# Aggregation of a graph layer: exact spans in visits of three and two edge tiles, VectorE's node loop written out, and the setup loads in another order

**Profile.** The page is one execution under the profiler, slowest core; times in us unless marked ns, Lnnn a source line. Parts: engine busy times, 40 slices in busy tenths (PEclk is TensorE's granted clock), DMA queues, the critical chain, the costliest instruction groups (busy, mean ns, idle before and its releaser), DMA issues. The chain is left out here.

```text
span 2657.5 us, 53246 instructions
## 1 busy us (share of the span) xinstructions
PE 2448.4 (92%) x12032; PEld 1387.5 (52%) x12033; DVE 1613.6 (61%) x4099; ACT 910.5 (34%) x1595; POOL 1238.8 (47%) x1258
## 2 busy tenths in 40 slices
PE   3999899999999888999999999999999849999995
PEld 2555566776666422333444444444444437777773
DVE  2555455564322144556666666666666676889986
ACT  0333344442111100001212222333333446777774
POOL 1444530000000277777777665555555214767774
PEclk9999899999999899999999999999999959999998
DMA  4333733331001377777777676666666475777775
GB/s 179 124 129 125 100 113 99 99 99 44 24 24 36 100 205 214 214 213 226 237 244 238 215 219 203 208 203 209 198 191 190 145 265 103 131 127 133 130 131 81
DMA packets 170291, 409.84 MB, mean 154 GB/s; under 512 B 38973, under 2 KB 39005, under 8 KB 169154
## 3 DMA queue, kind: packets, MB, share of 16 engines
q0 software_dynamic: 90512, 280.63, 39.8%
q1 hardware_dynamic: 51298, 76.55, 10.2%
q10 hardware_dynamic: 28368, 51.41, 5.6%
HBM read 339.66 MB, written 68.82 MB: 154 GB/s over the span
## 5 line engine op out<-in xcount | busy, mean ns | idle before, releaser
L1058 POOL DMA_INDIRECT rows<-h_rows,src_col x784 | 782.3, 998 | 477.9 <-PE acc_ps L1166 229.7
L1166 PE MATMUL acc_ps<-rows,W 128*128 x1776 | 836.5, 610 | 56.2 <-DVE W L1264 29.8
L1166 PEld LDWEIGHTS acc_ps<-rows,W 128*128 128x128 f32 x1776 | 310.4, 190 | 522.3 <-issue 521.5
L1264 DVE TENSOR_SCALAR W<-window,dst_col,w_col 128x128 f32<-128x128 f32 x888 | 298.8, 370 | 313.2 <-PE acc_ps L1166 261.2
L1611 POOL DMA_INDIRECT out<-y,token_of x105 | 168.5, 1605 | 115.1 <-issue 46.4
L1097 ACT ACTIVATE a_sd<-a_mv,cst 128x1 f32<-128x1 f32 x49 | 14.4, 295 | 591.8 <-DVE a_mv L1330 591.8
L651 POOL DMA_DIRECT2D alpha_d<-score x1 | 0.6, 573 | 461.6 <-DVE score L969 461.6
L1653 PE MATMUL o_ps<-w,hidT 128*128 x420 | 202.8, 605 | 8.5 <-DVE z L1713 2.7
L1643 PE MATMUL hid_ps<-xsT,w_now 128*128 128x128 f32 x1680 | 206.6, 277 | 0.2 <-issue 0.2
L1643 PEld LDWEIGHTS hid_ps<-xsT,w_now 128*128 128x128 f32 x1680 | 197.6, 193 | 1.0 <-issue 1.0
L775 PEld LDWEIGHTS q_ps<-hxnT,wqkv 128*128 128x128 f32 x1568 | 182.5, 193 | 12.0 <-issue 12.0
(11 more groups left out here) (301 smaller groups left out, 3430.7 us busy)
## 6 DMA issues: line engine op xcount, KB each, us to landing
lo_row<-src_lo SPq DMA_DIRECT2D x98, 256.0 KB, 3.3
xb<-in_x SPq DMA_DIRECT2D x49, 256.0 KB, 2.7
h_rows<-kb SPq DMA_DIRECT2D x49, 256.0 KB
fold_w<-in_x SPq DMA_DIRECT2D x49, 256.0 KB
rows<-h_rows,src_col POOLq DMA_INDIRECT x784, 3.7
a_own<-h_rows ACTq DMA_DIRECT2D x49, 256.0 KB, 3.8
a_xr<-in_x ACTq DMA_DIRECT2D x49, 256.0 KB, 5.2
out<-a_x ACTq DMA_DIRECT2D x49, 256.0 KB, 4.6
```

Source lines behind the costliest of these rows:

```text
L1058: nc.gpsimd.indirect_dma_start(G[:, n % ROWS, :], None, h_rows, bass.IndirectOffsetOnAxis(ap=src_col[:, n:n + 1], axis=0)).then_inc(row_in ...
L1166: nc.tensor.matmul(acc_ps[s][:], W[:, j, :], G[:, ds(row, 1), :].rearrange("p o d -> p (o d)"), start=(opens and j == 0), stop=(j == VT - ...
L1264: nc.vector.tensor_scalar(W[:, j, :], window[:], dst_col[:, ds(at_tile + j, 1)], w_col[:, ds(at_tile + j, 1)], ALU.is_equal, ALU.mult).the ...
```

**Starting point.**

| | us |
|---|---|
| median of 3 runs | 2663.34 (2662.54 to 2670.57) |
| the profiled execution | 2659.24, span 2657.5 |
| PE busy | 2448.4 (92%) |
| DVE busy | 1613.6 (61%) |
| POOL busy | 1238.8 (47%) |
| setup stage, to the first load of x | 0 to 47.4 |
| aggregation, first window to the last tile | about 914 to 2110 |

**Reference program.**

```
xn  = layernorm(x)
x1  = x + gnn(xn, edges) + linear_attention(xn)
out = x1 + mixture_of_experts(layernorm(x1))

gnn:  h = xn @ W.T;  e = leaky_relu((h@a_src)[src] + (h@a_dst)[dst])   # and a self loop per node
      alpha = softmax of e over the edges of one dst
      out   = segment_sum(alpha * h[src], dst) + bias;   gnn = xn + elu(out)
```

**Modification.** Three things change.

1. Spans. Each node tile multiplies as many edge tiles as its span has, at least nine. It has an opening visit of two, then `threes` visits of three and then `twos` visits of two (1 to 3 of them), two `Fori` loops on each engine. W has five slots: three for visits of three, two others for visits of two; the opening visit uses two of the three. In a visit of two VectorE may be at most two products ahead instead of three (the argument `used`). The setup arithmetic packs first tile, threes and twos into one number.
2. VectorE's node loop is written out for each of the 49 node tiles (`laid_out`), only the two loops of visits stay loops. It loads the ranges of four node tiles at once. The `window` of the next node tile is written by `place` right after the last visit, ahead of the tail, and no more in front of the opening visit.
3. Setup. The first two loads are the ones that the edge count needs, then five that the index arithmetic needs, then those of `u` and `wg`; `wqkv` (3 MB) comes last, and each group has a semaphore of its own. TensorE counts edges before it multiplies out `u`. The ranges are written to DRAM and read back in the next stage (with node tiles 3 and 5), and `wg` and `wqkv` are waited for in the next stage.

```diff
@@ setup, SyncE
-  for dst, src in (cst, wg, w_nat, wqkv, avec, temp, src_col, dst_i, lin_i, src_row, dst_row, last_i, last_bc): ... loaded
+  for dst, src in ((last_i, a["last_col"]), (cst[:], a["consts"])):
+      sp.dma_start(dst, src).then_inc(first_in, 16)
+  for dst, src in (lin_i, src_row, dst_i, dst_row, last_bc):
+      sp.dma_start(dst, src).then_inc(loaded, 16)
+  sp.dma_start(avec[:], a["avec"]).then_inc(u_in, 16)
+  sp.dma_start(w_nat[:], a["w_nat"]).then_inc(u_in, 16)
+  sp.dma_start(wg[:], a["wg"]).then_inc(wg_in, 16)
   sp.wait_ge(nothing_ready, 1)
   sp.dma_start(starts_d[0:EP, :]..., nothing).then_inc(zero_out, 16)
+  for dst, src in ((temp[:], a["temp"]), (src_col[:], a["src_col"]), (wqkv[:], a["wqkv"])):
+      sp.dma_start(dst, src).then_inc(wqkv_in, 16)
   sp.wait_ge(ints, 2)
   sp.dma_start(src_lo..., lin_lo[:]).then_inc(saved, 16)
-  sp.wait_ge(ints, 18)
-  sp.dma_start(ranges_d, rout_i[:, 0:2]).then_inc(saved, 16)
-  sp.wait_ge(saved, 32)
-  sp.dma_start(ranges[:], ranges_d...).then_inc(r_loaded, 16)
-  sp.wait_ge(r_loaded, 16)
+  sp.wait_ge(saved, 16)
   sp.wait_ge(zero_out, 16)
@@ setup, VectorE
-  dve.wait_ge(loaded, 208)
+  dve.wait_ge(first_in, 32)
   ... edge count ...
+  dve.wait_ge(loaded, 80)
...
-  step.done(nc.vector.tensor_scalar(rout[:, 3:4], rout[:, 2:3], 2.0, None, ALU.max))
+  # n = max(span, 9); q = round(n/3 - 1); r = n - 3q; threes = q - 4 + r; twos = 5 - r   (in rout, ten small operations)
@@ next stage, SyncE
+  if isinstance(t, int) and t == XR + 1:
+      sp.wait_ge(r_saved, 16)
+      sp.dma_start(ranges[:], ranges_d...).then_inc(r_loaded, 16)
   if isinstance(t, int) and t == XR - 1:
+      sp.dma_start(ranges_d, rout_i[:, 0:2]).then_inc(r_saved, 16)
@@ aggregation, TensorE
-  visit(start, first, s, True)
+  visit(at, first, s, OPEN, True)
...
-  with pe.Fori(start + 1, stop) as v:
-      visit(v, tile_at(v), s, False)
+  with pe.Fori(0, threes) as k:
+      done = pe.snap(k * VT + 2)
+      visit(pe.snap(at + done), tile_behind(pe, first, done, 3), s, THREE)
+  with pe.Fori(0, twos) as k:
+      done = pe.snap(threes * VT + k * 2 + 2)
+      visit(pe.snap(at + done), tile_behind(pe, first, done, 2), s, TWO)
@@ aggregation, VectorE
-  range_of = node_ranges(dve)
+  range_of = node_ranges(dve, 4)
+  def visit(u, at_tile, slots, used, opens=False):
+      n = len(slots)
+      for j, slot in enumerate(slots):
+          if j == 0:
+              hold(dve, summed, u + 1)
+          dve.wait_ge(row_used, u + (j + used))       # used: 1 for OPEN and THREE, 2 for TWO; row_used starts at 3
+          nc.vector.tensor_scalar(W[:, slot, :], window[:], ...).then_inc(w_ready, 1)
+      hold(dve, w_ready, u + n)
+      if opens:
+          nc.vector.memset(w_sum[:, 2, :], 0.0)
+          nc.vector.tensor_copy(w_sum[:, 0:2, :], W[:, slots[0]:slots[0] + n, :]).then_inc(summed, n)
+      else:
+          nc.vector.tensor_tensor(w_sum[:, 0:n, :], w_sum[:, 0:n, :], W[:, slots[0]:slots[0] + n, :], ALU.add).then_inc(summed, n)
-  for now, back, back2, back3 in lagged(dve, NT, 3, 3):
+  for now, back, back2, back3 in laid_out(NT, 3):
       if now:
-          first, start, stop = range_of(t)
-          nc.vector.tensor_scalar(window[:], C["iota_row"], C["tile_start"][:, ds(t, 1)], None, ALU.add).then_inc(window_ready, 1)
+          first, at, threes, twos = range_of(t)
           hold(dve, window_ready, t + 1)
-          visit(start, first, True)
+          visit(at, first, OPEN, 1, True)
...
+          with dve.Fori(0, threes) as k: ... visit(..., THREE, 1)
+          with dve.Fori(0, twos) as k: ... visit(..., TWO, 2)
+          if not isinstance(t, int) or t < NT - 1:
+              place(t + 1)
```

More of the change, by code:

```diff
@@ L110, in tiles, with laid_out @@
     yield n - 1, 0, n // r
+def laid_out(n, depth):
+    for tau in range(n + depth):
+        yield tuple((tau - k, (tau - k) % 2, (tau - k) // 2) if 0 <= tau - k < n else None for k in range(depth + 1))
 def parted(eng, cuts, n=NT):
@@ L236, in gps_layer @@
             wproj_in = sem("wproj_in")
+            rout_i = sb(sc, "rout_i", [NT, 4], I32)
+            first_in, u_in, wg_in, wqkv_in, r_saved, r_loaded = (sem(n) for n in ("first_in", "u_in", "wg_in", "wqkv_in", "range_saved", "range_loaded"))
             pj = ExitStack()
@@ L298, in _ @@
                     def _(pe):
[L299 to L305, removed]
                         pe.wait_ge(tallied, 4)
@@ L500, in _ @@
                                 pe.wait_ge(hb_ready, t + 1)
+                                if isinstance(t, int) and t == 0:
+                                    pe.wait_ge(wg_in, 16)
                                 for c in range(KC):
@@ L554, in of, with tile_behind @@
                         return second.pop()
-                    both = load(t, 1 if isinstance(t, int) else 2)
-                    second.extend(both[1:])
+                    both = load(t, min(some, NT - t) if some > 2 else 1 if isinstance(t, int) else 2)
+                    second.extend(both[:0:-1])
                     return both[0]
                 return of
-            def tile_of(eng, first, start):
-                offset = eng.snap(first - start * VT)
-                return lambda v: nc.s_assert_within(eng.snap((v * VT + offset) & ((1 << AT_BITS) - 1)), 0, ET - VT,
-                                                    skip_runtime_bounds_check_because="a node tile's visits end at most two edge tiles behind the last that is full")
+            def tile_behind(eng, first, n, width):
+                return nc.s_assert_within(eng.snap((first + n) & ((1 << AT_BITS) - 1)), 0, ET - width,
+                                          skip_runtime_bounds_check_because="a node tile's visits end with the edge tile of its last edge")
             normed = [fold_w[:, s, :] for s in (0, 1)]
@@ L1158, in total, with visit @@
                         nc.tensor.matmul(s_ps[:, 0:1], w_total[:], C["ones"], start=True, stop=True).then_inc(s_done, 1)
-                    def visit(v, at_tile, s, opens):
-                        for j in range(VT):
+                    def visit(u, at_tile, s, slots, opens=False):
+                        for j, slot in enumerate(slots):
                             row = pe.snap((at_tile + j) & (ROWS - 1))
                             pe.wait_ge(landed, at_tile + (j + 1))
-                            pe.wait_ge(w_ready, VT * v + j + 1)
-                            nc.tensor.matmul(acc_ps[s][:], W[:, j, :], G[:, ds(row, 1), :].rearrange("p o d -> p (o d)"), start=(opens and j == 0), stop=(j == VT - 1),
+                            pe.wait_ge(w_ready, u + (j + 1))
+                            nc.tensor.matmul(acc_ps[s][:], W[:, slot, :], G[:, ds(row, 1), :].rearrange("p o d -> p (o d)"), start=(opens and j == 0), stop=(j == len(slots) - 1),
                                              skip_group_check=True).then_inc(row_used, 1)
@@ L1298, in _ @@
                             t, s, i = now
-                            tile_at = tile_of(dve, first, start)
-                            with dve.Fori(start + 1, stop) as v:
-                                visit(v, tile_at(v), False)
-                            hold(dve, summed, stop + 1)
+                            with dve.Fori(0, threes) as k:
+                                done = dve.snap(k * VT + 2)
+                                visit(dve.snap(at + done), tile_behind(dve, first, done, 3), THREE, 1)
+                            with dve.Fori(0, twos) as k:
+                                done = dve.snap(threes * VT + k * 2 + 2)
+                                visit(dve.snap(at + done), tile_behind(dve, first, done, 2), TWO, 2)
+                            if not isinstance(t, int) or t < NT - 1:
+                                place(t + 1)
+                            hold(dve, summed, dve.snap(at + threes * VT + twos * 2 + 3))
                             nc.vector.tensor_tensor(w_sum[:, 0, :], w_sum[:, 0, :], w_sum[:, 1, :], ALU.add).then_inc(half_summed, 1)
```

91 lines of the change are left out of this document (50 added, 41 removed).

**After the run.** Run time went down by 1.8%.

The changed kernel takes 2618.3 us (median of 4 runs, 2613.3 to 2622.7) where the kernel before took 2665.6 beside it: ratio 0.982, 95% interval 0.981 to 0.984, which is 47 us less. Its profiled execution took 2618.08, span 2616.3. Against the profiled execution of before (span 2657.5) that is 41 us less, and the stages of the two traces place them. x is fetched 19.1 us earlier, and 14.5 of these are left at the first gather (904.2 to 889.7). From there to the first y product it is 1.1 less, the first nine node tiles behind it take 3.6 less, the forty behind them 21.5 less (760.1 to 738.6, each stretch from first y product to first y product), and the rest of the program 0.4 less.

What follows compares the result with a forecast made beforehand. Gathers were taken to pace the first nine node tiles, TensorE the later forty, loads and small steps the setup. Terms -44 - 16 + 21 + 6 - 18.5 = -51.5 gave 2608 to 2612, taken as 2609; range 2587 to 2638.

Steps and rivals of the forecast that it cites:

- Part 3: Aggregation, visits of two: TensorE stalls at pairs in the last forty node tiles, +21 us, bounds 0 to 48.
- Part 2: VectorE's start of a node tile: fewer range loads, no loop turn, earlier window, -16 us, bounds -25 to -5.
- Part 4: VectorE's node loop written out: constant addresses worth little, instruction fetch in time, 0 us, bound 25 us slower.
- Part 1: Aggregation, fewer products: 51 go in the last forty node tiles, six earlier ones hidden by gathers, -44 us.
- the first visit of the loop +6: Shorter opening visit brings TensorE to the loop earlier: 0.15 us for each of forty node tiles, +6, bounds 0 and 20.
- rival D: VectorE's written-out code: short loops over fetch-block borders fetch anew each turn, +131 us, 2740; with other slower ways 0.03.
- Part 5: Setup: reordered loads let x be fetched at about 29 us instead of 47.4, -18.5 us, bounds -23 to -12.
- Rival A: Visits of two without slack, +48 instead of +21, and openings and fetches +12 instead of +6: 2642 us, chance 0.13.
- rival B: Visits of two cost little, +5 in all, and the load's stall is gone: 2580 us, chance 0.12.
- ten-product node tiles: Sign in the aggregation: they take 15.7 to 16.5 us, where twelve products took 17.2, or 18.7 after a load.
- the wait for W of 30 to 50 us: Sign: TensorE's wait for W, mostly at visits of two and at every fourth node tile after a load; wrong over 70.
- The window of node tile 9: Sign: stands as far behind that of node tile 0 as before; first nine changing over 10 us would be wrong.

Runs made afterwards that it cites:

- e2: The changed kernel with spans rounded up to visits of three again (888 products, no visits of two), the rest of the change kept: 2613.6 us, ratio 0.981.
- e10: e2 with the ranges of one node tile loaded at a time, 49 loads instead of 13: 2611.2 us, ratio 0.981.
- e5: The changed kernel with loops of visits that count edge tiles themselves, so a turn has less address arithmetic: 2616.8 us, ratio 0.982.
- e9: e2 with VectorE's node loop as a loop over two node tiles again, ranges loaded for two at once: 2628.0 us, ratio 0.987.
- e3: The changed kernel with VectorE's node loop as a loop over two node tiles again, ranges loaded for two at once: 2656.3 us, ratio 0.997.
- e1: The kernel before with only the setup part of the change and the next stage's SyncE hunks: 2646.1 us, ratio 0.993.

**Why the prediction came out as it did.**

The forecast was 2609 with a range of 2587 to 2638; 2618.3 was measured. The 9 us between them are mostly part 3. That the rest is near is in part luck, since parts 2 and 4 had wrong reasons, so each step counts for itself.

- **Part 1, fewer products: -44, right.** 102 records less at 0.43 us between starts are 43.8 us. The first nine node tiles changed by 3.6 us, inside their scatter over the kernels (288.2 to 294.0), so the gathers hid most of their six, if not all.
- **Part 2, start of a node tile: -16, measured -13 with pairs behind it, and -24 without.** The openings fell from 28.0 to 14.6, and to 3.9 in e2. The prediction did see that pairs eat VectorE's slack, but gave a load 0.9 us of TensorE's time; it is 1.2 in the mean. Its 1.1 us of VectorE's time per load was near (1043 ns for seven registers), but not for its reason, that the number of registers is not what costs: two registers take VectorE 529 ns (e10), so each further one takes 103. The 785 of the earlier trace rows mixes seven loads of two registers with 21 of three, which last 747 to 1551 in that looped kernel (median 1015). The Trainium skill (Runtime: NRT & Kernel Launch, Instruction fetch mechanics) has about 200 ns per register. These loads read `ranges` on the chip and not HBM; by them it is 103 on VectorE, and eight take 566 on GpSimd, so the measurement decides against that figure here. e10 shows that with slack the kernel pays for neither the count of loads nor that of registers.
- **Part 3, visits of two: +21 at the turns, measured +28, and +5 more in the first product of each visit; the first visit of the loop +6, measured +3.7.** The step that failed is the second pair, 0.44 foreseen and 0.757 measured. The prediction took 0.53 us for the loop's turn, counted from the end of a visit's sum, and put it behind the pair's shorter sum. The bracket of that row names TensorE, but 0.53 was a whole turn and no wait: it starts at the sum's issue, 1.08 us ahead of the W, and runs under the sum of 0.56. Carried over to a sum of 0.43 that alone makes 0.65. The other 0.22 is the new loop's arithmetic, eleven instructions instead of nine and 1.30 us instead of 1.08. So 0.87 stand behind the sum, not 0.53. e5, with ten, takes 1.13 from the issue, and its stall is 0.532. First and third pair came near the prediction (0.245 and 0.264 against 0.24 and 0.23).
- **Part 4, written out: 0, wrong in what it covered.** No price of instruction fetch appeared (47 packets in the stretch instead of 20, and the 131 us of rival D are nowhere), so that rival fell. But the sum left the gain at nothing too, "since DVE waits for TensorE". That holds in the loop of visits and not at the openings, where TensorE waits for VectorE. e9 against e2 gives 14 us, e3 against the change 38, both with the four-range load in it. These and the terms of part 2 are not separate amounts: the openings are where both show.
- **Part 5, setup: -18.5, right.** x is fetched 19.1 us earlier, at 28.3 where 29 was foreseen, and by e1 it is 21.7 us of the median (14 to 26).
- **The sum for the forty** was -33 and came out as -21.5: fewer products -43.8, stalls ahead of visits and inside products +32.0, openings -13.4, the first visit of the loop +3.7. That parts 2 and 4 together, forecast at -16, came to -13 at the openings is luck: the count of loads that was to bring them is worth nothing in e10, and the writing out that was priced at nothing is worth 14 to 38.

Rival A (visits of two without slack, +48) was too high, rival B (+5) too low; 28 was measured, 33 with the first products. What none of them held is the question of order: the same visits with the pairs ahead of the threes are worth 19 us more.

Of the signs named, 1662 records, x at 27 to 31 us, ten-product node tiles of 15.6 to 16.0 us (17.1 after a load), the opening waits at every fourth node tile and the wait for W of 30 to 50 us (34.1 on the page, 26.1 in the forty) are there. The window of node tile 9 stands 433.2 us behind that of node tile 0, 433.7 before. The nine-product tiles, which the text did not single out, got slower: 15.6 us in the median with two pairs (14.9 to 17.0), where before they took 14.2 (13.7 to 16.2).

**What to carry to other kernels.**

Price a loop's turn from the issue of its last operation, under which it runs, and count its instructions: here eight, nine, ten and eleven of them took 1.02 (e2), 1.08, 1.13 and 1.30 us. Read from the end of the operation, it changes with that operation's length, and a bracket that names another engine doesn't prove a wait; look whether the gap stays the same whenever that engine was done. Work that gives the feeding engine the least slack belongs where its consumer has fixed work of its own and its buffers have long been free, and the roomy visits go last, so that the next start finds the engine ahead. Undo each part by itself before believing a sum that fits: here the part meant to save work earned nothing as ordered, and the one priced at nothing earned 14 to 38 us.

**What was not expected of the hardware.**

- Short loops on VectorE are bound by its sequencer: 1.30 us from the issue of a sum of 0.43 to the next W with nothing to wait for. One instruction less (e5) took 0.17 off the turn and 0.22 off the stall that it makes on TensorE.
- A register load of seven on VectorE lasts 1043 ns in the median, and one of two 529 (e10). In the looped kernel before, those of three scatter from 747 to 1551.
- The written-out node loop moved 47 packets of instructions (0.39 MB) instead of 20, and no stall shows.
- The same setup code leaves the first gather anywhere between 883.6 and 889.7 us in one execution each.
